# A BitNet feed-forward as the last stage of a vision tower: its order of work, its store and the clearing of semaphores changed

**Profile.** One profiled execution on the slowest core, in us unless ns is written; L12 is line 12 of the kernel. 1 busy time (PEld: TensorE's weight loads), 2 busy tenths in 40 slices (PEclk: granted clock), 3 DMA queues, 4 the chain that ended last, 5 costly groups with the idle time before them and its releaser, 6 DMA issues. The chain is left out here.

```text
span 2177.0 us, 49014 instructions
## 1 busy us (share of the span) xinstructions
PE 1733.3 (80%) x17474; PEld 1300.3 (60%) x17475; DVE 1244.9 (57%) x2473; ACT 1036.5 (48%) x1558; POOL 531.5 (24%) x525
## 2 busy tenths in 40 slices
PE   8999927999997710599999999992499999943774
PEld 6888814566654610488888888882255666521442
DVE  5888856787874252133333333332867777528774
ACT  6776624666663122233333333331166666434774
POOL 3333332222220047200000000004534343102552
PEclk9999957999998555799999999996699999976998
DMA  8400020111110135110010010002122222110002
GB/s 283 149 2 2 2 70 25 33 30 33 29 34 4 44 130 183 54 40 29 29 39 29 29 39 29 29 30 75 45 74 64 74 61 66 37 60 0 1 0 77
DMA packets 109079, 112.25 MB, mean 52 GB/s; under 512 B 15472, under 2 KB 100992, under 8 KB 108672
## 3 DMA queue, kind: packets, MB, share of 16 engines
q1 hardware_dynamic: 102656, 93.32, 13.7%
q0 software_dynamic: 6272, 16.85, 2.5%
HBM read 56.03 MB, written 31.53 MB: 40 GB/s over the span
## 5 line engine op out<-in xcount | busy, mean ns | idle before, releaser
L1707 DVE TENSOR_REDUCE at_MX<-at_BANKS 128x4 f32<-128x1024 f32 (+1 forms) x224 | 267.6, 1219 | 103.2 <-PE at_BANKS L1301 103.2
L2282 DVE SCALAR_TENSOR_TENSOR moe_XN<-moe_P,moe_XN 128x512 f32<-128x512 f32 x144 | 99.6, 692 | 359.7 <-PE moe_P L2146 359.7
L1077 ACT ACTIVATE at_PT<-at_BANKS 128x1024 f32<-128x1024 f32 (+1 forms) x256 | 227.0, 916 | 161.6 <-PE at_BANKS L1334 159.0
L2062 ACT ACTIVATE moe_XN<-moe_P 128x512 f32<-128x512 f32 x144 | 85.9, 597 | 325.0 <-PE moe_P L2146 325.0
L2159 PE MATMUL moe_PY<-moe_W2H,moe_XN 128*128 x1152 | 200.2, 273 | 2.3 <-DVE moe_XN L2286 2.3
L2146 PE MATMUL moe_P<-moe_XN,moe_W1H 128*128 128x256 f16 x1152 | 197.7, 274 | 3.2 <-DVE moe_XN L2275 1.5
L2146 PE MATMUL moe_P<-moe_XN,moe_W3H 128*128 128x256 f16 x1152 | 196.8, 273 | 0.0
L2146 PE MATMUL moe_P<-moe_XN,moe_W1L 128*128 128x256 f16 x576 | 157.6, 274 | 0.0
L2146 PE MATMUL moe_P<-moe_XN,moe_W3L 128*128 128x256 f16 x576 | 157.1, 273 | 0.0
L2159 PE MATMUL moe_PY<-moe_W2L,moe_XN 128*128 x576 | 157.0, 273 | 0.0
L864 POOL DMA_INDIRECT at_YG<-moe_ys,SLOTI x2 | 1.7, 854 | 603.2 <-POOLq L66 602.9
(11 more groups left out here) (391 smaller groups left out, 4267.7 us busy)
## 6 DMA issues: line engine op xcount, KB each, us to landing
tok_X<-in_x SPq DMA_DIRECT2D x48, 256.0 KB, 3.7
moe_RAW<-in_w SPq DMA_DIRECT2D x12, 1024.0 KB, 6.3
moe_xs<-tok_ZERO SPq DMA_DIRECT2D x36, 256.0 KB, 2.6
moe_XG<-moe_xs SPq DMA_DIRECT2D x36, 256.0 KB, 2.8
moe_ys<-moe_YB SPq DMA_DIRECT2D x36, 256.0 KB, 2.2
at_QS<-at_RH SPq DMA_DIRECT2D x128, 32.0 KB
at_QS<-at_RH SPq DMA_DIRECT2D x64, 64.0 KB
at_KS<-at_RKH SPq DMA_DIRECT2D x64, 64.0 KB
```

The source lines that it names most:

```text
L1077: nc.scalar.activation(PT[:, p % 4, :, 0:w_], slots.at(f"T{p}")[:, :, 0:w_], ACT.Exp, scale=SCALE).then_inc(pt, 1)
L1707: nc.vector.tensor_reduce(out, src, AX.X, ALU.max).then_inc(mx, 1)
L2062: nc.scalar.activation(SG[:, fp % 2], P13[:, fp % 2], ACT.Silu, scale=1.0 / WS).then_inc(sg, 1)
L2282: nc.vector.scalar_tensor_tensor(out=GF[:, fp % 2], in0=P13[:, 2 + fp % 2], scalar=1.0 / WS, in1=SG[:, fp % 2], op0=ALU.mult, op1=ALU.mult ...
```

**Timings so far.**

| what | before |
|---|---|
| time, median of 3 (lowest to highest) | 2173.76 us (2173.15 to 2177.06) |
| the profiled execution: time, span | 2178.81 us, 2177.0 us |
| mean granted TensorE clock, share of full speed | 0.898 |
| busy: TensorE, VectorE, ScalarE, POOL | 1733.3, 1244.9, 1036.5, 531.5 us |
| last stage, first instruction to end of the span | 1945.52 to 2177.0 us |

**Task.**

```python
def _weight_quant(w):
    scale = 1.0 / jnp.clip(jnp.mean(jnp.abs(w)), 1e-05)
    return jnp.clip(jnp.round(w * scale), -1.0, 1.0) / scale
def _act_quant(x):
    scale = 127.0 / jnp.clip(jnp.max(jnp.abs(x), axis=-1, keepdims=True), 1e-05)
    return jnp.clip(jnp.round(x * scale), -128.0, 127.0) / scale
def _bitlinear(x, w):
    return jnp.einsum('bsi,oi->bso', _act_quant(x), _weight_quant(w))
def _L1_ffn_ref(x, w_gate, w_up, w_down):      # x [16, 257, 256], inner width 1024
    gate = jax.nn.silu(_bitlinear(x, w_gate))
    up = _bitlinear(x, w_up)
    return _bitlinear(gate * up, w_down)
...
h = h + _L1_ffn_ref(_layernorm(h, axis=-1), L1_ffn_w_gate, L1_ffn_w_up, L1_ffn_w_down)
return h
```

**Change tried.** The semaphores of a stage are cleared by all five engines, a fifth each. In the last stage VectorE normalises before it waits for the weights' sums; the input scales are made in three parts (tiles 0 to 2, 3 to 17, 18 to 32), of which the second, and the third weight's levels, come after the first product and the last after the fifth. The up and down products wait for their own weight alone. Rounding of inputs goes from ScalarE to POOL, where a tile's input integers come ahead of the integers of products. TensorE turns the next inputs right after gate and up, and ScalarE copies them right after silu. Constants are folded, so that a tile has one small VectorE operation less. The steps are unrolled, and each tile of H is stored as it is ready. In the diff, longer runs of removed lines are left out; they stand in the functions above.

```diff
--- before.py
+++ after.py
@@ -64,10 +64,32 @@
 
     def clear(self):
         with self.nc.Block() as block:
+            fifth = lambda i: self.sems[i::5]
+
             @block.sync
             def _(sp):
-                for sem in self.sems:
+                for sem in fifth(0):
                     sp.sem_clear(sem)
+
+            @block.gpsimd
+            def _(pool):
+                for sem in fifth(1):
+                    pool.sem_clear(sem)
+
+            @block.scalar
+            def _(act):
+                for sem in fifth(2):
+                    act.sem_clear(sem)
+
+            @block.tensor
+            def _(pe):
+                for sem in fifth(3):
+                    pe.sem_clear(sem)
+
+            @block.vector
+            def _(dve):
+                for sem in fifth(4):
+                    dve.sem_clear(sem)
 
 
 
@@ -2301,7 +2323,7 @@
             block_steps(step)(dve)
 
 
-def bit_ffn(nc, H, ST, wg, wu, wd, ident):
+def bit_ffn(nc, H, ST, wg, wu, wd, ident, out):
 
 
     with ExitStack() as ctx:
@@ -2322,6 +2344,7 @@
         XR = s.sb("XR", [P, 2, D], F32)
         XI = s.sb("XI", [P, 2, D], BF16)
         XT = s.sb("XT", [P, 2, 2, P], BF16)
+        XW = s.sb("XW", [P, NT], F32)
         SG = s.sb("SG", [P, F], F32)
         U = s.sb("U", [P, 2, F], F32)
         UR = s.sb("UR", [P, 2, F], F32)
@@ -2342,6 +2365,7 @@
         id_in = s.sem("id_in")
         ones = s.sem("ones")
         wq = s.sem("weight_step")
+        wscale = s.sem("weight_scales")
         wtot = s.sem("weight_sums")
         xa = s.sem("x_normalised")
         xm = s.sem("x_maxima")
@@ -2361,27 +2385,21 @@
         ut = s.sem("u_copied")
         yf = s.sem("y_full")
         yd = s.sem("y_added")
+        out_done = s.sem("out_done")
         block = s.block()
 
+        XPARTS = [slice(0, 3), slice(3, 18), slice(18, NT)]
+
         def slots(step):
...
+            for k in range(NT + 3):
+                step(k)
 
         def live(t):
-            return not isinstance(t, int) or 0 <= t < NT
+            return 0 <= t < NT
 
         def after(eng, sem, count):
 
-            if not isinstance(count, int) or count > 0:
+            if count > 0:
                 eng.wait_ge(sem, count)
 
         @block.sync
@@ -2389,6 +2407,14 @@
             for m, w in enumerate((wg, wu, wd)):
                 sp.dma_start(RAW[:, m], w.rearrange("(k p) f -> p k f", p=P)).then_inc(w_in[m], 16)
             sp.dma_start(ID[:], ident).then_inc(id_in, 16)
+            for t in range(NT):
+                sp.wait_ge(yd, t + 1)
+                if t == CLS:
+                    sp.dma_start(out[:, 0, :], H[0:B, CLS, :]).then_inc(out_done, 16)
+                else:
+                    first = 1 + (t % 2) * P
+                    sp.dma_start(out[t // 2, first:first + P, :], H[:, t, :]).then_inc(out_done, 16)
+            sp.wait_ge(out_done, 16 * NT)
 
         @block.gpsimd
         def _(pool):
@@ -2398,25 +2424,31 @@
             pool.wait_ge(id_in, 16)
             pool.tensor_copy(IDB[:], ID[:]).then_inc(ones, 1)
 
-            def x_integers(t, par):
+            def x_integers(t):
+                par = t % 2
+                group = 0 if t < 3 else 1 if t < 18 else 2
+                pool.wait_ge(q1, 5 * group + 5)
+                after(pool, xi, t - 1)
+                pool.tensor_scalar(XR[:, par], XA[:, t], XS[:, t:t + 1], MAGIC, ALU.mult, ALU.add).then_inc(xr, 1)
                 pool.wait_ge(xr, t + 1)
                 after(pool, xp, t - 1)
                 pool.tensor_tensor(XI[:, par], XR[:, par], MAG[:].broadcast_to([P, D]), ALU.subtract).then_inc(xi, 1)
 
-            def u_integers(t, par):
+            def u_integers(t):
+                par = t % 2
                 pool.wait_ge(ur, t + 1)
                 after(pool, up_, t - 1)
                 pool.tensor_tensor(UI[:, par], UR[:, par], MAG[:].broadcast_to([P, F]), ALU.subtract).then_inc(ui, 1)
 
-            def step(k, odd):
+            def step(k):
+                if live(k + 2):
+                    x_integers(k + 2)
                 if live(k - 1):
...
+                    u_integers(k - 1)
+
+            x_integers(0)
+            x_integers(1)
+            slots(step)
 
         @block.scalar
         def _(act):
@@ -2429,43 +2461,42 @@
                 nc.scalar.activation(UR[:].rearrange("p a f -> p (a f)"), RAW[:, m], ACT.Abs, accum_out=WSUM[:, m:m + 1]).then_inc(ws, 1)
 
             act.wait_ge(ws, 3)
-            act.wait_ge(wq, 2)
+            act.wait_ge(wscale, 2)
             for m in range(3):
                 nc.scalar.activation(RAW[:, m], RAW[:, m], ACT.Copy, scale=WINV[:, m:m + 1], bias=MAGIC).then_inc(wr, 1)
 
...
+            def turn_x(t):
                 act.wait_ge(xp, t + 1)
                 after(act, up, t - 1)
-                nc.scalar.activation(XT[:, par], PX[:], ACT.Copy).then_inc(xt, 1)
-
-            def step(k, odd):
-                par, other = odd % 2, (odd + 1) % 2
+                nc.scalar.activation(XT[:, t % 2], PX[:], ACT.Copy).then_inc(xt, 1)
+
+            def silu(t):
+                act.wait_ge(gate, t + 1)
+                after(act, u, t)
+                nc.scalar.activation(SG[:], PG[:].rearrange("p a f -> p (a f)"), ACT.Silu, scale=XG[:, 0, t:t + 1]).then_inc(sg, 1)
+
+            def u_round(t):
+                act.wait_ge(q2, 4 * t + 3)
+                after(act, ui, t - 1)
+                nc.scalar.activation(UR[:, t % 2], U[:, t % 2], ACT.Copy, scale=Q2[:, t % 2, 2:3], bias=MAGIC).then_inc(ur, 1)
+
+            def turn_u(t):
+                act.wait_ge(up_, t + 1)
+                after(act, yf, t - 1)
+                nc.scalar.activation(UT[:, t % 2], PT[:], ACT.Copy).then_inc(ut, 1)
+
+            def step(k):
                 if live(k):
-                    act.wait_ge(gate, k + 1)
-                    after(act, u, k)
-                    nc.scalar.activation(SG[:], PG[:].rearrange("p a f -> p (a f)"), ACT.Silu, scale=XG[:, 0, bass.ds(k, 1)]).then_inc(sg, 1)
+                    silu(k)
+                if live(k + 1):
+                    turn_x(k + 1)
                 if live(k - 1):
-                    act.wait_ge(q2, 5 * (k - 1) + 4)
-                    after(act, ui, k - 2)
-                    nc.scalar.activation(UR[:, other], U[:, other], ACT.Copy, scale=Q2[:, other, 3:4], bias=MAGIC).then_inc(ur, 1)
+                    u_round(k - 1)
                 if live(k - 2):
...
+                    turn_u(k - 2)
+
+            turn_x(0)
+            slots(step)
 
         @block.tensor
         def _(pe):
@@ -2475,113 +2506,119 @@
             nc.tensor.matmul(PM[:, 0:3], ONES[:], WSUM[:, 0:3], start=True, stop=True).then_inc(wtot, 1)
             pe.wait_ge(ones, 3)
 
-            def turn_x(t, par):
+            def turn_x(t):
                 pe.wait_ge(xi, t + 1)
                 after(pe, xt, t)
                 for k in range(2):
-                    mm = nc.tensor.transpose(PX[:, k], XI[:, par, k * P:(k + 1) * P], IDB[:])
+                    mm = nc.tensor.transpose(PX[:, k], XI[:, t % 2, k * P:(k + 1) * P], IDB[:])
                 mm.then_inc(xp, 1)
 
-            def gate_up(t, par):
+            def gate_up(t):
                 pe.wait_ge(xt, t + 1)
                 for PS, m, used, done in ((PG, 0, sg, gate), (PU, 1, u, up)):
+                    if t == 0:
+                        pe.wait_ge(wq, 2 * m + 2)
                     after(pe, used, t)
                     for c in range(2):
                         for k in range(2):
-                            mm = nc.tensor.matmul(PS[:, c], XT[:, par, k], WQ[:, m, k * F + c * 512:k * F + (c + 1) * 512], start=(k == 0), stop=(k == 1))
+                            mm = nc.tensor.matmul(PS[:, c], XT[:, t % 2, k], WQ[:, m, k * F + c * 512:k * F + (c + 1) * 512], start=(k == 0), stop=(k == 1))
                     mm.then_inc(done, 1)
 
-            def turn_u(t, par):
+            def turn_u(t):
                 pe.wait_ge(ui, t + 1)
                 after(pe, ut, t)
                 for f in range(FC):
-                    mm = nc.tensor.transpose(PT[:, f], UI[:, par, f * P:(f + 1) * P], IDB[:])
+                    mm = nc.tensor.transpose(PT[:, f], UI[:, t % 2, f * P:(f + 1) * P], IDB[:])
                 mm.then_inc(up_, 1)
 
-            def down(t, par):
+            def down(t):
                 pe.wait_ge(ut, t + 1)
+                if t == 0:
+                    pe.wait_ge(wq, 6)
                 after(pe, yd, t)
                 for f in range(FC):
-                    mm = nc.tensor.matmul(PY[:, 0:D], UT[:, par, f], WQ[:, 2, f * D:(f + 1) * D], start=(f == 0), stop=(f == FC - 1))
+                    mm = nc.tensor.matmul(PY[:, 0:D], UT[:, t % 2, f], WQ[:, 2, f * D:(f + 1) * D], start=(f == 0), stop=(f == FC - 1))
                 mm.then_inc(yf, 1)
 
-            def step(k, odd):
-                par, other = odd % 2, (odd + 1) % 2
+            def step(k):
                 if live(k):
```

(113 more changed lines are left out.)

**After the run.** New time over old: 0.9648, so faster.

The changed kernel takes 2099.99 us (median; 2098.18 to 2103.68), the kernel before beside it 2175.41 us: a ratio of 0.9648, interval 0.9629 to 0.9667, so 75.4 us or 3.5% less. The profiled execution after took 2100.86 us, its span is 2099.0 us; the spans differ by 78.0 us.

The account below looks back on a forecast made before the run. The prediction saw the last stage as serial set-up, tiles waiting for turned inputs, and a late store. Savings of 14 us set-up, 26 tiles, 16 store and 10 clears sum to 66 us, giving 2108 us, between 2094 and 2128.

Parts of the forecast that it names:

- The tiles were held by the turn of the next inputs, not by a busy engine: Last stage's tiles before the change: TensorE waits 1.37 us per tile for the turned input, which ScalarE makes last; 4.84 us each.
- Moving the turn ahead lets VectorE's pass set the pace: Last stage's tiles: with the inputs' turn ahead on TensorE and ScalarE, VectorE should bind at 3.7 us.
- 3.9 us a tile, 28 tiles at 0.9, 26 us: Last stage's tiles: VectorE's 3.7 us, say 3.9 with hand-overs; 28 tiles at 0.9 save 26 us.
- The first product comes 24 us earlier, and about 10 us return between products: Last stage's set-up: first product some 24 us earlier, about 10 us returning as VectorE work between products; 14 us net.
- The store leaves 16 us: End of the last stage: only the last tile's store stays behind the last addition, 16 us less.
- The clears leave 10 us, as a fifth of each wait stays: Four earlier stage boundaries: a fifth stays; about 4 us saved after each attention, 1.5 after the other two, 10 us estimated.
- The rival, POOL paces the tiles at 7.5 us: Last stage's tiles: POOL, rounding inputs, contends with VectorE; 33 tiles lose 88 us, giving 2220 us; slower 0.02.

**Why the prediction was right, and which terms were off.**

The prediction was 2108 us with a range of 2094 to 2128; the kernel took 2100.0 us, against 2175.4 before. The main cause of the 75 us is that the tiles of the last stage come every 3.58 us instead of 4.84. Over the 32 steps from the first product to the last this pace is worth 40 us, of which 26 are left: the first eight steps, where VectorE now does the rest of the set-up, take 40.9 us, 12 more than at the pace, and before the change the first steps were some 2 us faster than the pace. In the profiled executions, 78 us apart, the set-up gives another 24 us, the store 17 and the clearing of semaphores about 9. The pace comes from the order of work: with one of two orders put back the changed kernel lost about 40 us, 2139.2 us for the inputs' turn last and 2142.2 us for the products' integers first on POOL.

- *The tiles were held by the turn of the next inputs, not by a busy engine.* Right. Before the change TensorE, VectorE and ScalarE were busy 71, 75 and 78% of a stretch in the middle (41.0, 43.7 and 45.5 of 58.08 us), and TensorE idled 1.37 us a tile. With the turn alone put back at the end of the step, the changed kernel went to 4.61 us a tile and 2139.2 us.
- *Moving the turn ahead lets VectorE's pass set the pace.* This step was too short. Alone, that move brings 4.84 to 4.46 us a tile and 13 us. The pace of such a pipeline is that of its longest ring, a chain from an instruction back to the same instruction of a later tile. Two rings stood in the way. One runs through TensorE's step and ScalarE's two copies (4.61 us in the changed kernel with the turn put back). One runs through the rounding of products, POOL's integers of products and of inputs, and the inputs' turn and copy (4.46 us in the kernel before with the turn moved alone; 4.92 in the changed kernel with POOL's order put back, where POOL also rounds the inputs). A third closes when POOL's order is changed and the inputs' rounding stays at the end of ScalarE's step: the products' integers, their turn and copy, the inputs' rounding and integers (4.84 us in the kernel before with the orders on TensorE, ScalarE and POOL changed and the rounding left there: 2175.8 us, no gain). So the orders and the move of the rounding are needed together, and the prediction gave a reason for the first alone; that the change opened the others too was luck in the forecast, for without them the tiles would not have come below 4.46 us. That VectorE's pass then sets the pace is half true: it is one part of a ring over two tiles of 7.15 us, with the down product, turn, copy and silu. With a small VectorE operation of 0.20 us put back, this ring took 7.35 us and the pace rose by 0.10, to 3.68.
- *3.9 us a tile, 28 tiles at 0.9, 26 us.* The mis-sized term: 3.58 us, so 1.27 us a tile and 35 us by the same count. The prediction took one small operation, 0.2 us, off VectorE's pass of 3.92 us and added 0.2 us for hand-overs. The hand-overs are 0.15 us (3.58 less 3.43), but the pass, from product to the end of the addition, shrank to 3.43 and not to 3.7. From product to the start of the addition it took 3.43 us in the loop before, 3.15 in the unrolled steps at the end of the same kernel, and 2.96 in the middle of the changed one; there, with the small operation put back, 3.15 again. So unrolling, which the prediction left out, goes with 0.28 us of VectorE's pass:

```profile
2057.73 0.48 DVE L2583 SCALAR_TENSOR_TENSOR H<-bit_PY,bit_WORTH,H 128x256 f32 x1
```

```profile
2145.45 1.28 DVE L2563 SCALAR_TENSOR_TENSOR bit_U<-bit_PU,bit_XG,bit_SG 128x1024 f32<-128x1024 f32 x1 [0.98 <-ACT bit_SG L2450]
...
2148.60 0.47 DVE L2583 SCALAR_TENSOR_TENSOR H<-bit_PY,bit_WORTH,H 128x256 f32<-128x256 f32 x1
```

  Both are the timeline of the kernel before. The first addition is in the loop, 3.43 us behind its product at 2054.30; the second is behind the loop, 3.15 us behind its product. A changed kernel with rolled steps was not tried, so what unrolling is worth in the pace is not shown.
- *The first product comes 24 us earlier, and about 10 us return between products.* Right: 23.8 us earlier, and 12 us return in the first eight steps. Putting the normalising back behind the weights' sums delayed the first product by 9.6 us.
- *The store leaves 16 us.* Right: the end of the last addition to the end of the span went from 19.7 to 2.9 us.
- *The clears leave 10 us, as a fifth of each wait stays.* The size was nearly right, the reason not: the waits at the four earlier boundaries went from 2.98, 5.27, 5.07 and 5.71 to 1.38, 2.56, 3.65 and 2.79 us, 8.7 us together, so about half stays; what fills it is open. After the two attentions 2.7 and 2.9 us went, where about 4 were forecast, and 1.6 and 1.4 after the other two, as forecast. The stage's start moved by 9.85 us, but it also moves by several us among kernels alike ahead of it. No run put the clears back alone.
- *The rival, POOL paces the tiles at 7.5 us.* It did not happen in the tiles: the rounding of a tile's inputs took POOL 0.48 us, and POOL was busy 65.2 of 78.68 us. No row of the prediction gives the 7.5. In the set-up POOL and VectorE did get in each other's way, as told at the end.

The Trainium skill (Perfetto Trace Analysis, Identifying the Most-Contended Engine and Optimization Strategy) says to optimise the busiest engine first, and to find its gaps and the semaphore behind each. Here the second half carried: before the change no engine passed 78%, and the gain came from where work stood in the rings; the 92 to 93% of three engines came only when the rings were open.

**What to carry to other kernels.**

When engines of a pipelined loop are each three quarters busy and the pace is longer than the longest pass, follow the chain, without a gap, from one instruction to the same instruction of the next tile through every engine's program order; its sum is the pace. A chain can also come round after two tiles, and then half of what is added to it shows in the pace. Look for the next ring before pricing the move: here the turns' order alone gave 0.38 us a tile, POOL's order on top of it took that away again as long as the rounding stayed on ScalarE, and all moves together, with VectorE's shorter pass, gave 1.27. Set-up that needs no late input goes under the loads, and stores go out tile by tile, as far as the trace shows a resource idle there.

**What the runs showed of the hardware that was not expected.**

POOL's instructions took two to five times as long beside certain VectorE work. The timeline of the changed kernel, POOL while VectorE makes the weights' levels from 1951.14 to 1956.40 us, and right after:

```profile
1952.82 2.50 POOL L2432 TENSOR_SCALAR bit_XR<-bit_XA,bit_XS 128x256 f32<-128x256 f32 x1
1955.40 1.46 POOL L2435 TENSOR_TENSOR bit_XI<-bit_XR,bit_MAG 128x256 bf16<-128x256 f32 x1
1956.84 0.47 POOL L2432 TENSOR_SCALAR bit_XR<-bit_XA,bit_XS 128x256 f32<-128x256 f32 x1
1957.40 0.61 POOL L2435 TENSOR_TENSOR bit_XI<-bit_XR,bit_MAG 128x256 bf16<-128x256 f32 x1
```

The same instruction took 2.50 us beside VectorE's tensor_scalar on 128x2048 and 0.47 without it; in the kernel with the normalising put back behind the weights' sums it took 1.37 and 1.44 us there, and 0.48 after. In the tiles, where VectorE multiplies out of PSUM and reduces, POOL's instructions keep 0.48, 0.61 and 1.89 us, so the rounding cost POOL 0.48 us a tile there and no more. The Trainium skill (SBUF — State Buffer, Who interferes with whom) says that VectorE's tensor_scalar can take a port pair which POOL shares, and that the loser waits for the whole instruction; the 2.50 against 0.47 us agrees.
